# Causal mask of the diagonal scores: a matmul onto the scores in place of a selection behind the exponential

**Profiler page.** The page is one execution under the profiler, slowest core; times in us unless marked ns, Lnnn a source line. Parts: engine busy times, 40 slices in busy tenths (PEclk is TensorE's granted clock), DMA queues, the critical chain, the costliest instruction groups (busy, mean ns, idle before and its releaser), DMA issues.

```text
span 2098.1 us, 49956 instructions
## 1 busy us (share of the span) xinstructions
PE 1551.9 (74%) x21856; PEld 1046.4 (50%) x21856; DVE 1617.7 (77%) x3771; ACT 569.6 (27%) x810; POOL 162.8 (8%) x137
## 2 busy tenths in 40 slices
PE   5763566766876777778787788478887888878786
PEld 4432454443544444445354456345565655647455
DVE  5972888888487686776767765578889889898897
ACT  2001122222332233333333336122313223131330
POOL 1001111110111011000101101000000000000000
PEclk9775555665555655655655666578988989889898
DMA  4578222220122020220202022200000000000000
GB/s 147 120 161 152 59 60 59 60 59 29 40 59 51 11 59 22 39 52 10 52 10 52 22 32 53 81 2 1 6 2 6 4 4 6 1 6 1 6 6 6
DMA packets 130498, 84.31 MB, mean 40 GB/s; under 512 B 100710, under 2 KB 118248, under 8 KB 125800
## 3 DMA queue, kind: packets, MB, share of 16 engines
q1 hardware_dynamic: 130280, 81.11, 16.9%
HBM read 31.54 MB, written 49.28 MB: 39 GB/s over the span
## 4 chain that ended last, share of the span: by engine, by line
DVE 35%; PE 28%; issue 19%; DMA 6%; SPq 6%; ACT 3%; POOL 3%; DVEq 0%; POOLq 0%
DVE mraw L1248 5%; DVE zb L1296 5%; DVE tb L1291 5%; PE pb L1012 4%; DMA ed_d<-ed 3%; DVE iv L1360 3%; PE pb L1026 3%; PE pb L1037 3%; PE pb L927 2%; DVE sv L1353 2%; DMA cst<-ed_d 2%; PE pb L937 2%; DVE r L1436 2%; DVE su L1447 2%; POOL cst L555 1%
## 5 line engine op out<-in xcount | busy, mean ns | idle before, releaser
L1248 DVE TENSOR_REDUCE mraw<-pb 128x2 f32<-128x1024 f32 (+3 forms) x304 | 354.2, 1165 | 127.4 <-PE pb L863 84.9
L858 PE MATMUL pb<-kall,qa 48*128 48x512 bf16 (+3 forms) x768 | 165.5, 470 | 207.9 <-DVE mraw L1248 174.3
L634 ACT ACTIVATE et<-pb 128x1024 f32<-128x1024 f32 x224 | 228.5, 1023 | 301.8 <-PE pb L874 300.5
L1291 DVE TENSOR_TENSOR tb<-cst,zb 128x31 f32<-128x31 f32 (+15 forms) x496 | 192.5, 388 | 67.5 <-POOL cst L555 55.1
L1296 DVE TENSOR_TENSOR zb<-zb,tb 128x31 f32<-128x31 f32 (+15 forms) x496 | 198.2, 400 | 13.4
L907 PE MATMUL pb<-et,a_all 128*9 128x128 f32 x3584 | 202.9, 365 | 1.8 <-ACT et L634 1.3
L1026 PE MATMUL pb<-r,hoty 128*128 128x64 bf16 x3072 | 131.0, 212 | 65.1 <-DVE r L1436 54.9
L858 PEld LDWEIGHTS pb<-kall,qa 48*128 48x128 bf16 x768 | 38.1, 110 | 270.6 <-DVE mraw L1248 226.3
L1026 PEld LDWEIGHTS pb<-r,hoty 128*128 128x128 bf16 x3072 | 124.6, 111 | 76.8 <-DVE r L1436 57.3
L874 PE MATMUL pb<-qm,kall 50*128 50x128 bf16 x2304 | 158.4, 280 | 0.7 <-ACT ed L634 0.7
L1012 PE MATMUL pb<-h2T,down_s 128*128 128x512 f32 x256 | 133.4, 675 | 34.2 <-ACT su L709 34.2
(11 more groups left out here) (191 smaller groups left out, 2304.5 us busy)
## 6 DMA issues: line engine op xcount, KB each, us to landing
ed_d<-ed SPq DMA_DIRECT2D x32, 1024.0 KB, 4.5
cst<-ed_d SPq DMA_DIRECT2D x128, 64.0 KB, 4.9
qs_d<-qkp SPq DMA_DIRECT2D x48, 128.0 KB, 2.4
ks_d<-qkp SPq DMA_DIRECT2D x48, 128.0 KB, 2.4
qa<-qs_d SPq DMA_DIRECT2D x64, 96.0 KB, 2.6
kall<-ks_d SPq DMA_DIRECT2D x8, 672.0 KB, 21.0
xin<-L_attn_hidden_states SPq DMA_DIRECT2D x4, 512.0 KB, 8.0
out<-xs SPq DMA_DIRECT2D x8, 256.0 KB, 2.2
```

The lines of the kernel that those rows point to most:

```text
L634: nc.scalar.activation(dst, src, ACT.Exp, scale=SCALE).then_inc(s["exp_done"], 1)
L858: last = mm(place, qa[64 * hh:64 * hh + KR, par, bb, g0 + m, :], kall[64 * hh:64 * hh + KR, batch(s_, bb), g0 + m, c0:c0 + w], start=True, ...
L1248: V.reduce_max(mraw[:, bb, :, g0:g0 + count, c0 // 512], pb[0][:, :].rearrange("p (e n) -> p e n", e=2)[:, :, 0:count * w].rearrange("p e ...
L1291: V.tensor_tensor(tb[:, 0:u, 0:w], xb[:, par, j:j + 1, u:].broadcast_to([P, u, w]), zb[:, par, 0:u, j:j + 1].broadcast_to([P, u, w]), ALU. ...
```

**Old kernel.**

- Median of three runs: 2095.23 us (2094.98 to 2101.68)
- The profiled execution: 2099.86 us
- Its span, first to last instruction: 2098.1 us
- Busy in the span: PE, DVE, ACT, POOL: 1551.9, 1617.7, 569.6, 162.8 us
- Mean granted TensorE clock: 0.704 of full speed

**Task.**

```
logits = einsum('bhqd,bhkd->bhqk', q, k) * scale
causal_mask = triu(full((s, s), -inf), 1)
probs = softmax(logits + causal_mask, axis=-1)
L = eye(s) - tril(probs, -1)
rhs = diagonal(probs)[..., None] * v
A = solve_triangular(L, rhs, lower=True)
attn_output = A.transpose(0, 2, 1, 3).reshape(b, s, HID)
out = attn_output @ Wd.T + bd
```

**Modification.** The causal mask of the diagonal exponents is no longer a selection on POOL. PE adds it to the scores ahead of the exponential: behind the eight matmuls of a diagonal chunk come two of 512 columns, one a bank, whose stationary matrix is `maskb` and whose moving matrix is the identity four times over. They add -1e30 where the key comes after the query, and the exponential of that is zero. The sums on PE and the store on SP now wait for the exponential and not for POOL. In the diagonal scores and in the maxima, the flag that opens an accumulation is set on the first matmul of a bank alone and no longer on each one. POOL's stream begins with a wait that it had through the selection.

```
-                    sp.wait_ge(s["ed_masked"], 2 * s_ + bb + 1)
+                    sp.wait_ge(s["exp_done"], chunk(s_, bb, 1) + 1)
...
-            def mask(s_, bb):
-                wait_alone(g, "exp_done", chunk(s_, bb, 1) + 1, "passed_pool")
-                block_ed = ed[:, edn(s_, bb), :, :, :]
-                nc.gpsimd.affine_select(out=block_ed, in_=block_ed, compare_op=ALU.is_ge, fill=zero, base=0,
-                                        pattern=[[0, G2], [0, 2], [1, P]], channel_multiplier=-1).then_inc(s["ed_masked"], 1)
...
             for s_ in range(STEPS):
-                mask(s_, 0)
-                mask(s_, 1)
+                if s_ == 0:
+                    for qk in range(2):
+                        g.wait_ge(s[parts_st[qk][1]], 16 * 24)
+                    g.wait_ge(s["exp_done"], 1)
                 clear_inverse(s_)
...
                         last = mm(place, qa[64 * hh:64 * hh + KR, par, bb, g0 + m, :], kall[64 * hh:64 * hh + KR, batch(s_, bb), g0 + m, c0:c0 + w],
-                                  start=True, stop=not last_block, skip_group_check=True)
+                                  start=m == 0, stop=not last_block, skip_group_check=True)
...
                     last = mm(to[:, k * P:(k + 1) * P], kall[64 * hh:64 * hh + KR + 2, batch(s_, bb), g2, j * P:(j + 1) * P],
-                              qm[64 * hh:64 * hh + KR + 2, par, bb, g2, :], start=True, stop=True)
+                              qm[64 * hh:64 * hh + KR + 2, par, bb, g2, :], start=n >= 2 or k % 4 == 0, stop=n >= 2, skip_group_check=True)
+                if n < 2:
+                    for hh in range(2):
+                        last = mm(to[:, hh * 512:(hh + 1) * 512].rearrange("p (k n) -> p k n", k=4), maskb[:, :], identb[:, :].unsqueeze(1).broadcast_to([P, 4, P]), start=False, stop=True, skip_group_check=True)
...
-                    if n < 2:
-                        pe.wait_ge(s["ed_masked"], 2 * s_ + bb + 1)
-                    else:
-                        pe.wait_ge(s["exp_done"], chunk(s_, bb, n) + 1)
+                    pe.wait_ge(s["exp_done"], chunk(s_, bb, n) + 1)
```

More of the change, by code:

```diff
@@ L109, in adaln_block @@
             "k1_ld", "ka_ld0", "ka_ld1", "kb_ld", "q_ld0", "q_ld1", "max_lg", "max_red", "mx_ready", "mT_done", "qm_ready", "es_ready",
-            "e_lg", "exp_done", "av_done", "ed_masked", "ed_st0", "ed_st1", "x_ld0", "x_ld1",
+            "e_lg", "exp_done", "av_done", "ed_st0", "ed_st1", "x_ld0", "x_ld1",
             "r_done", "rT_sb", "rn_ps", "r_evac",
@@ L118, in adaln_block @@
             "hot_y", "r_ready", "w_ps", "g_ready", "su_ps", "su_sb", "acc_ps", "out_ready", "out_st",
-            "dve", "passed_dve", "passed_pe", "passed_pool")
+            "dve", "passed_dve", "passed_pe")
         s = {n: sem(n) for n in names}
@@ L532, in _ @@
             nc.gpsimd.memset(qa[:, :, :, :, :], 0.0).then_inc(s["c_ready"], 1)
-            zero = g.to_reg(0.0)
             n = [0]
```

**Outcome.** Change in run time: -1.7%.

| | Before | Changed |
|---|---|---|
| Median | 2096.46 us (4 runs beside the changed kernel) | 2059.51 us (2055.86 to 2065.34, 4 runs) |
| Ratio, in brackets its 95% interval | | 0.9828 [0.9809, 0.9847] |
| The profiled execution, its span | 2099.86, 2098.1 us | 2059.68, 2057.8 us |
| Busy PE, DVE, POOL in the span | 1551.9, 1617.7, 162.8 us | 1573.1, 1570.7, 95.3 us |
| Mean granted clock | 0.704 | 0.728 |

The kernel is 37 us faster; 2065 us had been forecast. DVE's busy time fell by 47.0 us, and PE's rose by only 21.2 us, although 128 matmuls came in.

The account below looks back on a forecast made before the run. The attention stage was taken as a chain alternating between PE and DVE over pb[0]. Gains of 14.5 + 6.3 + 7.0 + 2.7 = 30.5 us, say 30, off the 2095.2 us median gave 2065 us; range 2048 to 2086.

Parts of the forecast that it names:

- The hold on DVE: Attention stage: POOL's selections hold DVE's two-SBUF-input instructions, 42.3 us in steps 1 to 14 and 3.4 us in step 15.
- The transfers behind the mask: POOL in the attention stage: the mask's 2.1 us delay of the two transfers behind it is worth nothing, except in step 0.
- The price of a pair: PE, behind each diagonal chunk: two mask matmuls take 0.97 us at the low clock, 0.49 at the high; 57 us in all.
- the visible price: Part of the 57 us of mask matmuls not hidden in PE's waits for DVE: 1.7 + 9.4 + 3.4 us.
- steps 1 to 5: Attention steps with the diagonal first: 16.3 us of holds less what shows of the pairs, a gain of 14.5 us.
- steps 6 to 11: Attention steps with the diagonal in the middle, between denser matmuls: a gain of 6.3 us out of 15.7 held.
- steps 12 to 14: Attention steps: 10.3 us of holds less 3.4 us that the pairs show, a gain of 7.0 us.
- rival A: Attention stage: the added dense matmuls raise PE's clock, so the pairs cost less and other matmuls shrink; 2050 us, chance 0.19.
- rival C: Only early steps pay; in steps 6 to 14 freed DVE only waits earlier for PE: 2078 us, chance 0.18 with other smaller gains.
- Step 15: Last attention step: 1.4 us of PE's wait for POOL and all 1.35 us of its wait for DVE's transposition go, 2.7 us.
- B: Hand-over of pb[0]: PE becomes the late engine and the kernel slower, 2107 us if nothing is hidden; chance 0.08 with D.
- D: Long DVE instructions stay because something else holds them, and the masks only add cost: 2110 us; chance 0.08 with B.

Follow-up runs that it names:

- e3_none: The changed kernel without the pairs of mask matmuls, so with no mask on the diagonal exponents: 2051.26 us.
- e4_none_held: The changed kernel without mask matmuls, with two POOL selections a step (steps 0 to 14) at the old place, on a tile nobody waits for: 2093.51 us.
- e2_written: The changed kernel with two POOL clearings of a spare tile, which only write, in place of each former selection: 2052.11 us.
- e9_more: The changed kernel with one matmul of 512 columns of zeros behind each of the 224 chunks that are not diagonal: 2075.12 us.
- e10_most: The changed kernel with two matmuls of 512 columns of zeros behind each of the 224 chunks that are not diagonal: 2058.05 us.

**Why the prediction was right, and where it was not.**

The forecast was 2065 us and the result 2059.5; later runs of the same kernel gave 2056.7 and 2057.5. By the stage, the gain was 39.9 us where the sum said 30.5. How near the sum came is in part luck as far as the stage goes: without its price for the pairs it stands at 42.3 + 2.7 = 45.0 us, where e3_none gains 38.2 in the stage, so it had too much gain and too much price. By the medians e3_none gains 45.4, and then only the price is off.

**The hold on DVE: right.** Rows 5 and 6 had shown it, and e4_none_held against e3_none isolates it. The reading as POOL's reads (rows 4 and 5: the clearing does no harm) is borne out by e2_written and by L558 in the changed kernel. No instruction of the inverse is over 0.73 us any more, and DVE's busy time fell by 45.4 us in the stage, where some 47 had been expected.

**The transfers behind the mask: right.** They were valued at nothing from the 475.1 us for which POOL waited for DVE. That wait is now 963.1 us, since the selections no longer break it up, and e4_none_held without that delay gains at most 3.8 us in the stage.

**The price of a pair: right; what shows of it: wrong.** 0.97 us at the low clock was read from rows 7 and is what the pairs take. The step that failed is the visible price: 1.7 + 9.4 + 3.4 = 14.5 us. In the profiled stages it showed 0.7 in steps 1 to 5, 1.3 in steps 6 to 11 and -2.9 in steps 12 to 14 (changed less none, in the table by steps), together about nothing; by the medians 5 to 8 us. Either is well under 14.5. (For steps 12 to 14 its working shows 0.2 + 0.75 us in step 13; three times that is 2.9 and not 3.4.) The working took the share of the high clock, 18%, from before and kept it. The pairs changed it: the stage went to 0.63, and 49.7 us of pairs gave back 22.5 us through other matmuls. That is the mechanism of rival A, which I gave 0.19; its 2050 came of taking the returned time to be on the path in full on top of the forecast's gains, and in the stage the gain of the rest was smaller than forecast. A also expected e3_none to be as slow as the changed kernel, which its stage bears out and its median does not; so the size of what came back on the path stays open.

**Steps 6 to 11: right that they give less than they hold, wrong why.** 6.3 of 15.7 us were forecast, mostly because of the pairs, and 10.5 came. e3_none without pairs gains only 11.8 there, in its one profile. So by it about 4 us of the hold is lost with or without pairs. That DVE then waits for PE instead, as rival C says, fits the stage as a whole: DVE's waits for PE's maxima rise from 115.8 to 122.2 us without a pair. C's "nothing" is far off.

**Steps 12 to 14** gave 10.0 of 10.3 us. The fourth chunk of step 13, charged 0.75 us, did not show in the sum.

**Step 15: 2.9 us for 2.7, but by another way.** On PE's timeline of the changed kernel:

```profile
1242.85 0.60 PE L873 MATMUL pb<-identb,maskb 128*128 128x512 bf16 x2
1243.39 1.06 PE L902 MATMUL pb<-ed,cst 128*9 128x128 f32 x32
...
1255.63 1.18 PE L922 MATMUL pb<-rn,vt 32*32 32x8 f32 x64 [2.57 <-DVE vt L1299]
```

The wait for POOL went, as forecast. The 1.35 us for DVE's transposition did not: it is 2.57 us. PE comes earlier, as the 32 sums take 1.06 us instead of 1.90. Before, the granted clock fell at 1280.7 us, within PE's wait for POOL; without that wait it stays high until 1257.4 us here, past these sums. That the wait brought it down is a reading and was not tested.

**Rivals B and D** are out. Behind the pairs PE is not later than DVE by what B needs: twice the pairs, twice its price, still cost 2 to 3 us. D's long instructions are gone.

**What to carry to other kernels.**

Here a DVE instruction with two SBUF inputs beside a long POOL instruction that reads SBUF was held for nearly all of it (27 of 32 times), so look for outliers of one line's duration (2171 ns where the median is 375, in L1291 before) before valuing a POOL instruction by POOL's own idle time; 30 selections that nobody waits for cost 34 to 42 us in all. Work added to a PE that runs at a mixed clock is not to be priced at the clock of the profile before: weigh what it takes, what lies in PE's waits, and what the other matmuls give back if the clock rises. The last can go either way, as 109 us of zeros cost 18 us and 159 us cost none, so it wants a run.

**What was not expected of the hardware.**

- PE's granted clock in the stage rose with every dose of added matmuls: 0.60 (none), 0.63, 0.66 (twice), 0.68 (e9_more), 0.76 (e10_most). The time does not follow the dose: 1082.5, 1080.8, 1082.1, 1099.3, 1080.4 us. The execution of 1082.5 us is the slowest of its kernel's four. Why the single zero of e9_more costs what the double one of e10_most does not is open.
- A change from half-array to whole-array matmuls and back, with a moving matrix read with a repeat, added nothing that the traces show to 0.97 us a pair at the low clock.
- The start of the stage moves by 8.6 us between profiles (195.6 to 204.2 us). Of this 5.7 us are there at the first reduction of maxima (141.0 to 146.6 us), in work that no kernel here changed; the rest is step 0, which has selections or pairs of its own. The cause was not looked into.
